# Attention scores and their weighing taken two sequences at a time

**Profiler page.** One profiled execution on the slowest core, in us unless ns is written; L12 is line 12 of the kernel. 1 busy time (PEld: TensorE's weight loads), 2 busy tenths in 40 slices (PEclk: granted clock), 3 DMA queues, 4 the chain that ended last, 5 costly groups with the idle time before them and its releaser, 6 DMA issues.

```text
span 434.3 us, 16380 instructions
## 1 busy us (share of the span) xinstructions
PE 311.5 (72%) x5556; PEld 253.8 (58%) x5557; DVE 345.1 (79%) x1125; ACT 254.2 (59%) x599; POOL 230.8 (53%) x218
## 2 busy tenths in 40 slices
PE   0798988577664667657578988989999899992000
PEld 0465544465444455445457878888888888882000
DVE  4499689999997999998968867767777667672597
ACT  1266586455757557879955556665656656562441
POOL 1239930127877688887766775655555344442000
PEclk9999998565775868586659999999999999997555
DMA  7900800504165442550131232222122221112944
GB/s 199 209 3 13 195 2 14 148 3 118 49 171 167 127 108 58 162 191 22 36 75 45 74 87 68 73 73 60 53 58 55 56 58 49 56 44 57 320 102 103
DMA packets 41608, 38.68 MB, mean 89 GB/s; under 512 B 9789, under 2 KB 34880, under 8 KB 41552
## 3 DMA queue, kind: packets, MB, share of 16 engines
q1 hardware_dynamic: 32720, 25.81, 23.8%
q0 software_dynamic: 4352, 8.47, 6.1%
q10 hardware_dynamic: 4480, 3.64, 3.0%
HBM read 25.75 MB, written 12.67 MB: 88 GB/s over the span
## 4 chain that ended last, share of the span: by engine, by line
PE 31%; issue 14%; DVE 12%; POOL 9%; DMA 4%; SPq 2%; ACT 1%; ACTq 1%; POOLq 0%; DVEq 0%
PE ps L937 13%; PE ps4x L946 12%; POOL sorted_rows L1558 5%; PE ps4x L929 3%; DVE work L1492 2%; DMA qk<-y_rows 2%; DVE work L1474 2%; DMA y_rows<-work 1%; DVE work L1135 1%; POOL h2x L1551 1%; PE ps4x L811 1%; POOL y_rows L1614 1%; DMA work<-sorted_rows 1%; PE ps L799 1%; DVE work L1160 1%
## 5 line engine op out<-in xcount | busy, mean ns | idle before, releaser
L1614 POOL DMA_INDIRECT y_rows<-work x72 | 71.0, 986 | 70.4 <-DVE work L1417 62.5
L1558 POOL DMA_INDIRECT sorted_rows<-h2x,pos x64 | 71.3, 1114 | 27.0 <-issue 16.2
L937 PE MATMUL ps<-work,gz 128*128 128x128 f32 x576 | 81.3, 285 | 0.3 <-issue 0.3
L946 PE MATMUL ps4x<-kv,work 128*128 x576 | 78.0, 279 | 4.2 <-ACT work L635 4.1
L635 ACT ACTIVATE work<-work 128x512 f32<-128x512 f32 x72 | 45.4, 630 | 55.7 <-DVE work L1412 38.3
L937 PEld LDWEIGHTS ps<-work,gz 128*128 128x128 f32 x576 | 71.4, 195 | 4.1 <-issue 0.8
L946 PEld LDWEIGHTS ps4x<-kv,work 128*128 128x128 f32 x576 | 70.5, 193 | 5.4 <-issue 5.4
L1412 DVE TENSOR_TENSOR work<-ps,gz 128x512 f32<-128x512 f32 x72 | 49.8, 691 | 14.6 <-PE ps L937 13.9
L630 ACT ACTIVATE gz<-qk 128x644 f32 x72 | 53.2, 740 | 13.3 <-issue 7.6
L1120 DVE TENSOR_TENSOR_SCAN work<-work,diag 128x512 f32<-128x512 f32 x32 | 43.8, 1373 | 0.0
L1417 DVE TENSOR_TENSOR work<-ps4x,gz 128x128 f32<-128x128 f32 x72 | 21.0, 291 | 15.7 <-PE ps4x L946 13.8
(11 more groups left out here) (219 smaller groups left out, 664.2 us busy)
## 6 DMA issues: line engine op xcount, KB each, us to landing
work<-a_rows SPq DMA_DIRECT2D x64, 128.0 KB, 2.7
work<-sorted_rows SPq DMA_DIRECT2D x72, 65.0 KB, 1.8
qk<-in_w SPq DMA_DIRECT2D x1, 2048.0 KB, 9.3
out_x<-xs SPq DMA_DIRECT2D x30, 64.0 KB, 1.8
y_rows<-work POOLq DMA_INDIRECT x72, 2.3
xs<-in_x SPq DMA_DIRECT2D x4, 256.0 KB, 8.4
sorted_rows<-h2x,pos POOLq DMA_INDIRECT x64
qk<-y_rows SPq DMA_DIRECT2D x2, 512.0 KB
```

The source lines that it names most:

```text
L937: last = nc.tensor.matmul(hidden_of[m][:, c * P:(c + 1) * P], w1e[m4][:, c * P:(c + 1) * P], xTe[m], start=True, stop=True)
L946: last = nc.tensor.matmul(ps[4 + m][:, 0:P], ge[m][:, c * P:(c + 1) * P], w2s[:, bass.ds(e * F + c * P, P)], start=(c == 0), stop=(c == FC ...
L1558: nc.gpsimd.indirect_dma_start(sorted_rows, bass.IndirectOffsetOnAxis(ap=pos[q % 2][:, k * B + b:k * B + b + 1], axis=0), h2x[q % 2][:, b, ...
L1614: nc.gpsimd.indirect_dma_start(y_rows, bass.IndirectOffsetOnAxis(ap=idy[m].bitcast(I32), axis=0), ye[m], None, bounds_check=bound, oob_is_ ...
```

**Starting point.**

| | before |
|---|---|
| time, median of 3 runs | 433.63 us (433.08 to 435.02) |
| profiled execution, own time | 436.23 us |
| profiled execution, span | 434.3 us |
| TensorE matmul busy | 311.5 us (72%) |
| VectorE busy | 345.1 us (79%) |
| ScalarE busy | 254.2 us (59%) |
| GpSimd busy | 230.8 us (53%) |
| mean granted TensorE clock | 0.832 |

**Computes.**

```python
q = _silu(x @ Wq.T).reshape(b, n, H, HD)
k = _silu(x @ Wk.T).reshape(b, n, H, HD)
v = _silu(x @ Wv.T).reshape(b, n, H, HD)
f = jax.nn.log_sigmoid(x @ Wf.T)
k = k / jnp.maximum(jnp.linalg.norm(k, axis=-1, keepdims=True), EPS_NORM)
def step(S, inp):
    qt, kt, vt, ft = inp
    S = jnp.exp(ft)[..., None, None] * S + kt[..., :, None] * vt[..., None, :]
    o = jnp.einsum('bhk,bhkv->bhv', qt, S)
    return (S, o)
...
gate = jax.nn.sigmoid(x @ Wg1.T @ Wg2.T)
o = o * gate
...
x = x + ga * attention(h)
h = _layernorm(x) * (1 + cb) + sb
x = x + gb * experts(h)
```

**Modification.** The scores of two sequences go to columns 0 to 127 and 128 to 255 of the four banks, behind one opening product and one wait. One VectorE instruction then weighs both, 1024 columns in each row, where two of 512 did. A step has two such pairs where it had four single sequences. The weighing of sequences 2 and 3 stands where that of sequence 2 stood, ahead of `stats_B` and `state_chain`. The second pair's scores stand where those of sequence 1 stood, ahead of the output projection. In step 0 the last four gate products follow the scores and the state updates.

```diff
-            def scores(n, b):
-                t, m = n * B + b, n % 2
-                if b == 0:
+            def scores(n, pair):
+                first, m = n * B + 2 * pair, n % 2
+                if pair == 0:
                     pe.wait_ge(S("Qx_ready"), n + 1)
                     wait(pe, S("o1_ready"), n)
                 else:
-                    pe.wait_ge(S("P_ready"), t)
+                    pe.wait_ge(S("P_ready"), first)
                 open_group(rowbank[0:C, 0, 0:1])
-                for c in range(NC):
-                    at = b * P + c * C
-                    for g in range(G):
-                        rows = slice(g * C, (g + 1) * C)
-                        q = Qx[m][rows, :].rearrange("p (s w) -> p s w", s=HG)[:, :, at:at + C]
-                        last = nc.tensor.matmul(rowbank[c * C:(c + 1) * C, g, 0:P], kT[rows, n, at:at + C], q, start=True, stop=True)
-                last.then_inc(S("A_done"), 1)
+                for b in (2 * pair, 2 * pair + 1):
+                    for c in range(NC):
+                        at = b * P + c * C
+                        for g in range(G):
+                            rows = slice(g * C, (g + 1) * C)
+                            q = Qx[m][rows, :].rearrange("p (s w) -> p s w", s=HG)[:, :, at:at + C]
+                            last = nc.tensor.matmul(rowbank[c * C:(c + 1) * C, g, b % 2 * P:(b % 2 + 1) * P], kT[rows, n, at:at + C], q, start=True, stop=True)
+                last.then_inc(S("A_done"), 2)
@@
                 scores(n, 1)
                 if A: output_projection(n - 1)
-                scores(n, 2)
                 state_updates(n)
                 if A: turn_x2(n - 1)
-                scores(n, 3)
                 if A: router(n - 1)
@@
             scores(0, 0)
-            for b in range(1, B):
-                gate_products(2 * b)
-                gate_products(2 * b + 1)
-                scores(0, b)
-                if b == 1:
-                    state_updates(0)
+            gate_products(2)
+            gate_products(3)
+            scores(0, 1)
+            state_updates(0)
+            for k in range(4, NT):
+                gate_products(k)
@@
-            def weigh(n, b):
-                t = n * B + b
-                dve.wait_ge(S("A_done"), t + 1)
-                dve.wait_ge(S("E_ready"), t + 1)
-                dve.wait_ge(S("kd_ready"), 2 * n + b // 2 + 1)
-                e = ab[t % 8].rearrange("p (g w) -> p g w", g=G)
-                nc.vector.tensor_tensor(e, e, rowbank[:, :, 0:P], ALU.mult).then_inc(S("P_ready"), 1)
+            def weigh(n, pair):
+                first = n * B + 2 * pair
+                dve.wait_ge(S("A_done"), first + 2)
+                dve.wait_ge(S("E_ready"), first + 2)
+                dve.wait_ge(S("kd_ready"), 2 * n + pair + 1)
+                e = ab_of[n % 2][:, 2 * pair * W:2 * (pair + 1) * W].rearrange("p (s g w) -> p g s w", s=2, g=G)
+                nc.vector.tensor_tensor(e, e, rowbank[:, :, 0:2 * P].rearrange("p g (s w) -> p g s w", s=2), ALU.mult).then_inc(S("P_ready"), 2)
@@
                 decay_rows(n, 3)
-                weigh(n, 1)
                 factors_A(q)
                 add_attention(q)
                 if more: decay_rows(n + 1, 0)
                 if not more: full_blocks()
-                weigh(n, 2)
+                weigh(n, 1)
                 stats_B(q)
                 state_chain(n)
-                weigh(n, 3)
                 if more: decay_rows(n + 1, 1)
```

More of the change, by code:

```diff
@@ L1346, in _ @@
             dve.wait_ge(S("mod_evac"), 1)
-            weigh(0, 1)
             nc.vector.tensor_scalar(modT[:, 3], modT[:, 3], 1.0, None, ALU.add).then_inc(S("modt_evac"), 1)
@@ L1350, in _ @@
             output_weights()
-            weigh(0, 2)
+            weigh(0, 1)
             dve.wait_ge(S("modt_evac"), 2)
@@ L1355, in _ @@
             decay_rows(1, 0)
-            weigh(0, 3)
             running_decays(1)
```

**Estimate beforehand.** VectorE was taken to bound the attention steps: -0.8 us for merged weighings + 1.35 us for late first weighings, less a few tenths for bubbles that close, is about 0, so 433.6 us, range 430.6 to 436.4.

**Outcome.** Change in run time: +0.87%.

The kernel with the change took 437.52 us (437.05 to 438.52, 4 runs), before 433.37 us in the same call: a ratio of 1.0087, interval 1.0064 to 1.0110, so about 4 us slower.

What follows compares the result with a forecast made beforehand.

Steps and rivals of the forecast that it cites:

- VectorE bounds these steps: Eight attention steps, about 60 to 216 us: VectorE busy 19.5 of 20 us between 140 and 160 us, TensorE 13.2.
- One weighing of 1024 columns for two of 512 saves 0.05 us a pair, and all of it counts: VectorE's weighing: 1.11 us against 1.16 for two, 0.05 us for each of 16 pairs, 0.8 us saved in all.
- The first weighing of a step comes about 0.45 us late in three steps: Steps near 119, 140 and 198 us: first weighing waits for two sequences' scores, 3 x 0.45 = 1.35 us lost.
- The output projection starts 0.8 us later, into 0.7 us of slack: TensorE, behind the second score pair: projection ends near 146.1 us, just as VectorE wants it, so nothing was charged.
- the strongest way to slower: Projection late in every step at the low clock, 0.5 us in each of seven, giving 437 us; slower overall 0.23.
- The row positions come 0.5 us later to GpSimd: Row positions reach GpSimd 0.5 us later in the attention steps, into 1.7 us of its idle time.
- The state scan is not delayed by the last weighing ahead of it: VectorE: weighing the last sequence ahead of the state scan delays the scan by what its successor gains.

**Why the prediction was wrong: the output projection had less slack than was forecast, and came later.**

The prediction was 433.6 us, no change, range 430.6 to 436.4 us; measured 437.52 us against 433.37 us, 0.87% slower.

The main cause: by working in pairs, TensorE gives its results to VectorE too late, and in these steps VectorE has no time to spare. VectorE's wait for the output projection rose from 0.3 us in one step to 4.9 us in seven, its wait for the first scores of a step from 0.3 to 1.4 us, together 5.7 us. With the projection put ahead of the second score pair and the placing of rows ahead of the first weighing, the two kinds of wait fell to 0.6 us, all wide weighings stayed, and the kernel took 432.44 us, 0.27% under before (interval 0.9946 to 1.0001). With the pair in the second half of the step alone, where no result comes late, it took 432.77 us, a ratio of 0.9967 (0.9940 to 0.9993). A step that nothing else disturbed shows the cause alone: the second step grew by 0.74 us, with a wait for the projection of 0.81 us.

Point by point:

- VectorE bounds these steps: right for time added. One more product of 0.6 us in five steps, placed where neither scores nor projection depend on it, cost 3.1 us, and 0.6 us in each undisturbed step.
- One weighing of 1024 columns for two of 512 saves 0.05 us a pair, and all of it counts: the size was right, the second half was not shown. From its start to its successor's it takes 1.11 to 1.14 us, where 1.11 us was forecast, against 1.17 us for two. In the seven steps this is 0.6 us. But in the two kernels without the late results an undisturbed step was 0.1 us longer than before (19.05 to 19.14 against about 18.98 us), as the one-hot product (VectorE's marking of the chosen experts) there mostly took 0.15 us more.
- The first weighing of a step comes about 0.45 us late in three steps, 1.35 us: near in sum, in part by luck. It waited 0.74 and 0.66 us in two steps, 1.1 us more than before. In the third, near 119 us, VectorE came late enough. And near 202 us the wait is not from the longer group alone: TensorE stood still for 0.65 us ahead of the last 3 of the pair's 64 products, with no releaser shown.
- The output projection starts 0.8 us later, into 0.7 us of slack, and ends just as VectorE wants it, so it costs nothing: this is the step that failed. The 0.7 us were read from one step, where the projection took 1.69 us at a mean granted clock of 0.62. At the low clock (0.50) it takes 1.95 us. In three other steps of before the slack was only 0.41 to 0.43 us, and in the first step VectorE already waited 0.32 us. The delay was also larger than 0.8 us. Where the first weighing was on time, the projection started 0.9 to 1.3 us later, behind a pair of 1.66 us where a group of 0.73 us stood. In two steps it started 1.7 to 1.8 us later, because the second pair can open only after the first weighing, which was late and twice as long. VectorE came no later to meet it in the undisturbed steps, but 0.16 us earlier. So it waited 0.48 to 0.85 us in each of seven steps, where the sum had zero. The sentence on the strongest way to slower named this very wait, at the low clock and at 0.5 us in each of seven steps, and its 437 us is close to what was measured.
- The row positions come 0.5 us later to GpSimd, into 1.7 us of its idle time: they did come later, but in an undisturbed step of before the idle time was 1.30 us, and its wait for them grew to 1.84 us. What that costs was not separated. One pair of steps bears on it: with the projection moved alone, so that the positions stay late, the second step took 19.36 us; with the positions early too it took 19.10 us, and VectorE waited in neither.
- The state scan is not delayed by the last weighing ahead of it: right, since the pair in the second half alone lost nothing.

The account of the second step in the two traces: 0.81 us of waiting and 0.15 us more for the one-hot product, less 0.09 us for the weighings and 0.14 us of a gap ahead of the residual that the wait now covers, make 0.73 us of the 0.74 us. Over all seven steps: 5.7 us of new waits, 0.1 us more for weighted values and state terms, and 0.2 us for the gating product. Off this go 0.6 us for the weighings, 0.8 us for that gap, and 1.1 us by which the one-hot product and the decay scans became shorter in sum. That makes the 3.5 us measured. In the third step alone 1.4 us was given back, where the one-hot product took 0.23 us instead of 1.30 and the last scan 1.21 instead of 1.53 us: GpSimd's first product, beside which they are otherwise longer, began only at 136.69 us, when the one-hot product was over and the scan had 0.4 us to go. In four other steps the one-hot product took 0.15 us more.

What stays open is the split. The projection moved alone took 435.45 us (1.0042), the placing of rows moved alone 435.31 us (1.0022), lower than the 436.3 us or more that the waits for TensorE led to expect. It lengthened the waits for the projection to 6.7 us, but in a step with a wait of 1.30 us the one-hot product fell from 1.44 to 0.22 us and the step was only 0.13 us longer. So the price of a late result depends on where it puts VectorE beside GpSimd, a part of the loss may be that of the late row positions, and only the sum of both moves is shown. Nor is the gain of 0.3% in the two best kernels shown to be that of the wide weighings. In their traces 1.75 and 1.8 us of it lie in the third step, where in before two pauses of TensorE, 2.88 and 1.87 us, kept VectorE waiting for 2.6 us.

On those hidden waits: one-hot product and GpSimd product take turns. In before the one-hot product began at 173.92 us and lasted 1.30 us, to 175.22 us; GpSimd's product of 1.08 us from 174.05 us ended at 175.13 us; undisturbed the one-hot product lasts 0.22 us. The Trainium skill, SBUF — State Buffer, section "Who interferes with whom", states that a VectorE instruction with two SBUF inputs contends with a GpSimd instruction that reads SBUF, and that the ports they share are held by one of them at a time. The trace agrees that one waits for the other, and both inputs of the one-hot product lie in SBUF. Which of the two held the ports the start times do not tell: the one-hot product is shown as starting 0.13 us first, and yet it is the one that became longer.

**What to carry to other kernels.**

Making a group of instructions twice as large to save an instruction's fixed cost also makes its consumer wait for the whole of it, and holds back whatever stands behind it on the producer: here 0.6 us was saved and 5.7 us of waits came in seven steps. When a chain alternates between two engines, add up both delays, the later start and the longer run, before comparing with the slack. And read the slack in every step, not in one: it was 0.75 us where the clock happened to be higher and 0.43 us in a usual step, and there it met a delay of 1.0 us. Then put the work that others wait for ahead of the enlarged group, or enlarge only the group behind which nothing urgent stands.

**What the runs showed of the hardware.**

- Busy time of VectorE contains waiting for GpSimd: the same one-hot product took 0.22 or 1.30 to 1.45 us, the same decay scan about 1.2 or 2.33 us.
- It goes the other way too: a GpSimd indirect send of 0.96 us took up to 2.20 us when a VectorE scan ran. In the steps of all eight traces, every send that took over 1.3 us ended 0.75 to 0.82 us behind the end of a scan. Each engine so keeps the other in step, and time added to VectorE ahead of the scan was not absorbed by the waits behind it.
- TensorE stood still once in nearly every step with no releaser shown, mostly 0.8 to 1.9 us among the products for weighted values, and 3.29 us in the third step, in which 2 MB of expert weights were loaded. The other load of 2 MB, in the sixth step, met no pause above 2.1 us in any trace. Among the products for weighted values the pauses mostly hid in slack; one of 0.92 us inside a score pair did not. Their cause was not tried.
